# Attention output through DRAM instead of TensorE transposes, and a new order of key and query blocks in the ring

### What does this kernel compute?

```python
q = rope((x @ Wq).reshape(b, s, 32, 16).transpose(0, 2, 1, 3))
k, v = ...                         # 8 kv heads in layer 0, 32 in layer 1
scores = einsum('bkgqd,bkmd->bkgqm', q, k) / sqrt(16)
scores = where(tril, scores, -inf)
attn = softmax(scores, axis=-1)
out = einsum('bkgqm,bkmd->bkgqd', attn, v)
return out.transpose(...).reshape(b, s, 512) @ Wo
```

### Which lines change?

The transpose of a unit's output on TensorE, its ring entry, the reciprocals on 128 partitions and the scaling by VectorE go away. Instead SyncE stores the copied outputs and sums to DRAM (four transfers a unit), loads the outputs back into the freed columns of `units` with head and dimension on the partitions, and the sums packed over 128 partitions. VectorE inverts the packed sums at key block 12 of the following unit, SyncE stores them and loads them back repeated over the 16 rows of each head, and GpSimd multiplies once for every two units. The output projection reads the result as its transposed operand directly, so its gathers, transposes and copies go away; the last unit's path runs at the start of that stage. The ring order becomes query, key, key, query. The value matmuls come after the even key blocks, four blocks behind instead of two, and always directly after a key block.

```diff
-VALUES_AFTER = 2
+VALUES_AFTER = 4
-OUT_AT = 6
-COPY_AT = [2 * HALF_DONE[0] + 2 + VALUES_AFTER, 3]
+INVERT_AT = 12
+PACKED = GH * SEQ // P
+COPY_AT = [2 * HALF_DONE[0] + 2 + VALUES_AFTER, VALUES_AFTER + 1]
+def pack_sums(sp, scratch, spread, units, unit, pair, parity, loaded):
+    heads = scratch[3][bass.ds(unit, 1), :, :, :]
+    values = heads[:, :, 0:HD, :].rearrange("a j d t -> (a j) d t")
+    sums = heads[:, :, HD:VW, :].rearrange("a j o (n w) -> (a j) (o n) w", w=PACKED)
+    sp.dma_start(spread[:, SEQ:SEQ + PACKED], sums).then_inc(loaded, 16)
+    sp.dma_start(pair_columns(units, pair, pair_rows(parity)), values).then_inc(loaded, 16)
+def invert_sums(nc, spread, ready):
+    nc.vector.reciprocal(spread[:, SEQ + PACKED:], spread[:, SEQ:SEQ + PACKED]).then_inc(ready, 1)
+def store_inverse(sp, scratch, spread, unit, stored):
+    rows = scratch[4][bass.ds(unit, 1), :, :].rearrange("a j (n w) -> (a j n) w", w=PACKED)
+    sp.dma_start(rows, spread[:, SEQ + PACKED:]).then_inc(stored, 16)
+def spread_inverse(sp, scratch, spread, unit, parity, loaded):
+    rows = scratch[4][bass.ds(unit, 1), :, :].rearrange("a j t -> (a j) t").unsqueeze(1).broadcast_to([GH, HD, SEQ])
+    sp.dma_start(spread[pair_rows(parity), 0:SEQ], rows).then_inc(loaded, 16)
+def scale_out(pool, spread, units, pair, scaled):
+    at = pair_columns(units, pair, slice(0, P))
+    pool.tensor_tensor(at, at, spread[:, 0:SEQ], ALU.mult).then_inc(scaled, 1)
...
             for i in range(NK):
-                out.append(("k", i, 0))
                 ahead = v + 1 + (i + LEAD) // NQ
-                if ahead < UNITS:
-                    out.append(("q", (i + LEAD) % NQ, ahead - v))
-                if outputs and i == OUT_AT:
-                    out.append(("o", 0, -1))
+                pair = [("q", (i + LEAD) % NQ, ahead - v), ("k", i, 0)]
+                out += [e for e in (pair if i % 2 == 0 else pair[::-1]) if e[0] == "k" or ahead < UNITS]
...
+                for i in range(2 * SETS):
+                    load(six * 2 * SETS + SETS + i, i % SETS)
+                    store(six * 2 * SETS + i)
+                    pack(six * 2 * SETS + i, six * SETS + i // 2, i % 2)
+                    shift(six * 2 * SETS + 2 + i, (2 + i) % SETS)
+                    finish(six * 2 * SETS + i, six * SETS + i // 2, i % 2)
...
-            def out_turn(v, banks):
-                pe.wait_ge(out_copied, 2 * v)
-                for qt in range(TPB):
-                    mm = nc.tensor.transpose(banks[:, qt // 4, qt % 4 * P:(qt % 4 + 1) * P], sums[:, qt * P:(qt + 1) * P], k.ident[:, :])
-                mm.then_inc(out_turned, 1)
...
-                    after = order[pos + 1][0] if pos + 1 < len(order) else "k"
-                    step = max(n for kd, n, _ in order[:pos + 1] if kd == "k")
-                    if after == "k":
-                        done = step - 1 - VALUES_AFTER
+                    if kind == "k":
+                        done = i - VALUES_AFTER
...
-                if h == 0 and not first(v):
-                    act.wait_ge(out_turned, v)
+                if h == 0 and not first(v):
+                    act.wait_ge(out_stored, 64 * v)
...
-            def scale(v, banks):
...
+            def invert(v):
+                dve.wait_ge(sums_loaded, 32 * (v + 1))
+                if not first(v):
+                    dve.wait_ge(inverse_stored, 16 * v)
+                invert_sums(nc, spread, inverse_ready)
...
-                        mm = nc.tensor.matmul(tail["banks"][t % tail["depth"]][:, :], r["xT"][:, kt, t * P:(t + 1) * P], w["o"][:, kt, :],
-                                              start=(kt == 0), stop=(kt == KT - 1))
-                    mm.then_inc(tail["y_ready"], 1)
-                    if not last or t + 2 < TPC:
-                        pe_turn(k, pe, r, *later(c, t, 2))
+            for n in range(NT):
+                b, tile = divmod(n, TPB)
+                if n == TPB:
+                    pe.wait_ge(last_scaled, 1)
+                tail_free(pe, tail, "normalized", n // TPC, n % TPC)
+                for kt in range(KT):
+                    turned = units[:, 2 * (b * KT + kt):2 * (b * KT + kt) + 2, :].rearrange("p a n -> p (a n)")
+                    mm = nc.tensor.matmul(tail["banks"][n % tail["depth"]][:, :], turned[:, tile * P:(tile + 1) * P], w["o"][:, kt, :],
+                                          start=(kt == 0), stop=(kt == KT - 1))
+                mm.then_inc(tail["y_ready"], 1)
```

More of the change, by code:

```diff
@@ L483, in placed, with pair_columns, pair_rows, attend @@
     return out
-def attend(k, layer, kv_heads, scratch, units):
+def pair_columns(units, pair, rows):
+    return units[rows, bass.ds(2 * pair, 2), :].rearrange("p a n -> p (a n)")[:, 0:SEQ]
+def pair_rows(unit):
+    return slice(unit % 2 * HR, (unit % 2 + 1) * HR)
+def pack_sums(sp, scratch, spread, units, unit, pair, parity, loaded):
[15 more added lines that the diff above has]
+    pool.tensor_tensor(at, at, spread[:, 0:SEQ], ALU.mult).then_inc(scaled, 1)
+def attend(k, layer, kv_heads, scratch, units, spread):
     nc = k.nc
@@ L490, in attend @@
     KP = max(1, GV // 2)
-    q_parts, k_parts, shift_rows = scratch
+    q_parts, k_parts, shift_rows, out_rows, inverse_rows = scratch
     HP = HD * GH
@@ L573, in shift, with store, pack, finish @@
                     sp.dma_start(q_stack[slot][at, :, :].bitcast(F32), by_pair[e, :, :, :]).then_inc(shift_loaded[slot], 16)
+            def store(v):
+                sp.wait_ge(out_copied, 2 * v + 2)
+                for j in range(GH):
+                    sp.dma_start(out_rows[bass.ds(v, 1), j, :, :].rearrange("a r t -> (a r) t"), sums[32 * j:32 * j + VW, :]).then_inc(out_stored, 16)
+            def pack(v, pair, parity):
+                sp.wait_ge(out_stored, 64 * (v + 1))
+                sp.wait_ge(v_staged, 2 * pair + 2)
+                pack_sums(sp, scratch, spread, units, v, pair, parity, sums_loaded)
+            def finish(v, pair, parity):
+                sp.wait_ge(inverse_ready, v + 1)
+                store_inverse(sp, scratch, spread, v, inverse_stored)
+                sp.wait_ge(inverse_stored, 16 * (v + 1))
+                if parity == 0:
+                    sp.wait_ge(spread_free, pair + 1)
+                spread_inverse(sp, scratch, spread, v, parity, inverse_spread)
             load(0, 0)
@@ L579, in _ @@
             shift(1, 1)
[L580 to L583, removed]
-            load(UNITS - 1, (UNITS - 1) % SETS)
-            shift(UNITS - 2, (UNITS - 2) % SETS)
-            shift(UNITS - 1, (UNITS - 1) % SETS)
+            with sp.Fori(0, (UNITS - 4) // (2 * SETS)) as six:
+                for i in range(2 * SETS):
[4 more added lines that the diff above has]
+                    finish(six * 2 * SETS + i, six * SETS + i // 2, i % 2)
+            load(UNITS - 1, (UNITS - 1) % SETS)
+            for v in range(UNITS - 4, UNITS - 1):
+                store(v)
+                pack(v, v // 2, v % 2)
+                if v + 2 < UNITS:
+                    shift(v + 2, (v + 2) % SETS)
+                finish(v, v // 2, v % 2)
+            store(UNITS - 1)
+            sp.wait_ge(out_stored, 64 * UNITS)
+            sp.wait_ge(sums_loaded, 32 * (UNITS - 1))
+            sp.wait_ge(inverse_spread, 16 * (UNITS - 1))
         @block.gpsimd
@@ L608, in mask, with scale @@
                                                pattern=[[0, 2], [1, P]], channel_multiplier=-1).then_inc(diagonals_masked, 1)
+            def scale(pair):
+                pool.wait_ge(sums_loaded, 64 * (pair + 1))
+                pool.wait_ge(inverse_spread, 32 * (pair + 1))
+                pool.sem_inc(spread_passed, 1)
+                scale_out(pool, spread, units, pair, spread_free)
+            pool.sem_inc(spread_free, 1)
             for u in range(2):
                 stage(u, u)
[L612 to L618, removed]
-                mask(v, v * NS)
-                if v + 2 < UNITS:
-                    stage(v + 2, (v + 2) % SETS)
+            for v in range(2):
+                mask(v, v * NS)
+                stage(v + 2, (v + 2) % SETS)
+            with pool.Fori(0, (UNITS - 4) // (2 * SETS)) as six:
+                for i in range(2 * SETS):
+                    mask(six * 2 * SETS + 2 + i, (2 + i) * NS)
+                    stage(six * 2 * SETS + 4 + i, (4 + i) % SETS)
+                    if i % 2:
+                        scale(six * SETS + i // 2)
+            for v in range(UNITS - 2, UNITS):
+                mask(v, v * NS)
+            scale(UNITS // 2 - 2)
+            pool.wait_ge(spread_free, UNITS // 2)
         MASKS_TO = [sum(PAIRS * sum(kb * P == a for kb, a, _ in KEY_SLOTS[t]) for t in range(s + 1)) for s in range(NS)]
@@ L627, in counted @@
             kind, i, ahead = e
-            return {"k": NK, "q": NQ, "o": 1}[kind] * (v + ahead) + i + 1
+            return {"k": NK, "q": NQ}[kind] * (v + ahead) + i + 1
         def freed(pe, v, order, before, pos):
@@ L635, in freed @@
```

(91 more changed lines are left out.)

16 lines of the change are left out of this document (6 added, 10 removed).

### What does the profiler show before the change?

How to read it: one execution, slowest core, us unless ns; L and a number is a source line. 1 busy time by engine, 2 the same in 40 slices (tenths; PEclk the granted TensorE clock), 3 DMA queues, 4 the chain that set the end, 5 groups by cost and what they waited for, 6 DMA issues and landing times. The chain is left out here.

```text
span 2153.5 us, 33387 instructions
## 1 busy us (share of the span) xinstructions
PE 1861.7 (86%) x11120; PEld 883.9 (41%) x11120; DVE 1198.5 (56%) x2014; ACT 810.6 (38%) x1022; POOL 458.9 (21%) x841
## 2 busy tenths in 40 slices
PE   6958878888888897999598888888875899999998
PEld 3534434344434454444244343334332444444443
DVE  5677877676753554556678776778469331010101
ACT  2105655555675343110056555656732211110100
POOL 3302212112121212233021121222245420000000
PEclk9968998898999898999679999999988899999999
DMA  7333321212300000223544334334042210000000
GB/s 286 117 84 47 48 48 25 47 29 43 48 4 1 0 0 20 88 98 118 69 62 62 52 44 62 51 45 61 4 145 79 71 42 20 0 20 0 19 0 20
DMA packets 57872, 111.84 MB, mean 52 GB/s; under 512 B 19687, under 2 KB 20727, under 8 KB 57224
## 3 DMA queue, kind: packets, MB, share of 16 engines
q1 hardware_dynamic: 54104, 98.81, 22.5%
q0 software_dynamic: 2048, 9.51, 1.5%
q10 hardware_dynamic: 1584, 1.57, 0.2%
HBM read 77.36 MB, written 32.51 MB: 51 GB/s over the span
## 5 line engine op out<-in xcount | busy, mean ns | idle before, releaser
L765 ACT ACTIVATE att_probs<-banks 128x1024 f32<-128x1024 f32 x576 | 568.0, 1024 | 476.9 <-PE banks L670 476.2
L809 DVE TENSOR_REDUCE att_chunk_max<-banks 128x2 f32<-128x1024 f32 (+2 forms) x640 | 626.8, 1009 | 201.2 <-PE banks L660 115.9
L650 PE MATMUL banks<-att_k_stack,att_q_stack 48*128 48x512 f32 (+3 forms) x1536 | 333.6, 441 | 146.6 <-ACT att_probs L765 94.8
L607 POOL TENSOR_SCALAR_AFFINE_SELECT att_probs<-att_probs 128x256 f32<-128x256 f32 x512 | 198.9, 406 | 839.0 <-ACT att_probs L765 831.8
L692 PE MATMUL banks<-att_probs,att_v_unit 128*17 128x512 f32 (+3 forms) x3072 | 319.1, 511 | 7.6 <-ACT att_probs L765 3.4
L670 PE MATMUL banks<-att_q_stack,att_k_stack 50*128 50x512 f32 (+3 forms) x1536 | 287.6, 417 | 35.7 <-issue 19.6
L1417 PE MATMUL banks<-ffn_xT,w_gate_up 128*128 128x512 f32 (+1 forms) x704 | 304.7, 595 | 0.7 <-ACT ffn_xT L232 0.7
L650 PEld LDWEIGHTS banks<-att_k_stack,att_q_stack 48*128 48x128 f32 x1536 | 162.5, 207 | 232.0 <-ACT att_probs L765 143.9
L670 PEld LDWEIGHTS banks<-att_q_stack,att_k_stack 50*128 50x128 f32 x1536 | 136.8, 197 | 263.5 <-issue 137.1
L1417 PEld LDWEIGHTS banks<-ffn_xT,w_gate_up 128*128 128x128 f32 (+1 forms) x704 | 132.6, 189 | 171.7 <-issue 170.7
L369 PE MATMUL banks<-proj_xT,w_front 128*128 128x512 f32 x416 | 187.5, 604 | 5.8 <-ACT proj_xT L232 5.8
(11 more groups left out here) (123 smaller groups left out, 1566.8 us busy)
## 6 DMA issues: line engine op xcount, KB each, us to landing
att_q_stack<-q_parts SPq DMA_DIRECT2D x192, 128.0 KB, 4.6
q_parts<-proj_parts SPq DMA_DIRECT2D x32, 512.0 KB, 2.8
att_k_stack<-k_parts SPq DMA_DIRECT2D x96, 128.0 KB, 6.6
k_parts<-proj_parts SPq DMA_DIRECT2D x20, 512.0 KB, 2.7
att_k_stack<-k_parts SPq DMA_DIRECT2D x96, 64.0 KB, 4.2
gate_up_room<-in_qweight_gu SPq DMA_DIRECT2D x8, 688.0 KB
x<-in_x SPq DMA_DIRECT2D x4, 1024.0 KB, 11.2
out<-x SPq DMA_DIRECT2D x16, 256.0 KB, 2.0
```

The source lines that it names most:

```text
L607: pool.affine_select(out=block, in_=block, compare_op=ALU.is_ge, fill=0.0, base=0, pattern=[[0, 2], [1, P]], channel_multiplier=-1).then_i ...
L650: mm = nc.tensor.matmul(banks[:, e, at:at + b - a], q_stack[slot][rows, p, qt * P:(qt + 1) * P], k_stack[slot][rows, p % KP, a:b], start=T ...
L765: nc.scalar.activation(probs[(c * NS + s) % PROB_SETS][p][:, :, :], ring[(begin + pos) % RING][:, :, :], ACT.Exp, scale=1 / HD ** 0.5).the ...
L809: r = nc.vector.reduce_max(tile[:, 2 * p:2 * p + 2, to:to + 1], banks[:, :, at:at + b - a], AX.X)
```

### How fast was the old version?

| | us |
|---|---|
| median of the runs | 2149.63 |
| profiled execution, its own time | 2155.21 |
| its span | 2153.5 |
| TensorE busy | 1861.7 (86%) |
| VectorE busy | 1198.5 (56%) |
| ScalarE busy | 810.6 (38%) |
| GpSimd busy | 458.9 (21%) |
| TensorE busy in 1250 to 1300 us (attention, layer 1) | 42.99 |
| VectorE busy in the same stretch | 39.98 |
| ScalarE busy in the same stretch | 31.81 |
| VectorE busy in 1600 to 1650 us (output projection, layer 1) | 46.68 |
| 352 matmuls of the down projection (L1431), 128 rows by 512 columns | 153.7 |
| 26 copies of out and sums (L755) in 1100 to 1500 us | 15.5 |

### What was predicted before the run?

Attention was taken as bound by a chain through the three-bank ring, with no engine full. Savings of 29 + 14 + 10 - 4 = 49 us gave 2101 us, between 2070 and 2133 us.

### Faster or slower?

Run time went up by 17.0%.

The changed kernel took 2512.52 us (median of four runs, 2504.86 to 2524.56) against 2149.76 us, a ratio of 1.170 (1.164 to 1.175): 363 us slower. The prediction was 2101 us, between 2070 and 2133.

A forecast was written before the change was run, and what follows sets the result against it.

The forecast's parts named there:

- The stores, loads and spreads through DRAM run beside the work, on the DMA queue: In attention, the output's DRAM transfers were claimed to overlap other work; only 4 us was charged, at the attentions' ends.
- the ends of attention: At each attention's end, the last store and load were estimated to cost 4 us, subtracted from the gain.
- The gain without the path: Gains before the 4 us cost: 29 us and 14 us in attention, 10 us in layer 0's output projection.
- the new order: In attention's ring, two query blocks side by side were to save 0.05 us a cycle, 14 us.
- The removed transposes, scaling and gathers: In attention, 29 us saved over 32 units; in layer 0's output projection, 10 us without gathers, transposes and copies.
- the half that was assumed: In attention, about half of 1.10 us transposes and 0.85 us scaling wait counted as hidden, leaving 0.9 us a unit.
- The output stages: Output projection: layer 0 saves 6 us on matmuls and some 4 us at the start; layer 1 saves 0 us.
- The way to the other side that was named: In attention, adjacent queries delay following key blocks, 0.3 us a cycle, 86 us lost, about 2200 us; slower: chance 0.10.

### Why was the prediction wrong?

The main cause of the measured outcome: each unit (four heads of one batch) stores its heads in four transfers of 17 rows, and these ran on one of the 16 DMA engines, row after row, so that 272 KB took 12.5 us, with work that doesn't need them waiting behind. Cut into transfers of 16 rows and one of the four sums, with the same bytes, the kernel took 2213.1 us instead of 2512.5. With the loads and the spreading of the inverses widened too it took 2161.7 us. Together that is 351 us of the 363 us lost.

| | us | less than the line above |
|---|---|---|
| changed kernel | 2512.5 | |
| store in transfers of 16 rows | 2213.1 | 299.4 |
| loads and spread of the inverses widened as well | 2161.7 | 51.4 |
| output path left out for 14 units of 16 | 2106.0 | 55.7 |
| the kernel before | 2149 to 2150 | |

The stretch from 1100 to 1500 us of the kernel before, attention of layer 1 (busy us of TensorE, weight loads, VectorE, ScalarE and GpSimd, granted clock, DMA share, GB/s):

```profile
1100.00:1500.00 400.00, 341.32 (x3406) 161.20 (x3406) 305.63 (x362) 240.02 (x258) 86.60 (x217) 0.97 0.42 55
```

Point by point:

- **"The stores, loads and spreads through DRAM run beside the work, on the DMA queue", with 4 us in the sum for the ends of attention: this step failed.** It named no length for one unit's chain and nothing that waits for it. Room there was: the DMA share of the kernel before is 0.42 in the row above. With the path left out for 14 units of 16 the kernel takes 2106 us, so the path cost 406 us. Nothing in the trace before held a transfer of 17 rows, but the diff did. The Trainium skill, page "DMA: Bandwidth & Descriptors", section "Why a DMA increments its semaphore by 16 and not by 1", says that a transfer is split over the largest number of engines, up to 16, that divides the sizes of the outermost dimensions (of size above one) of both sides. By that rule 17 rows get one engine, and a transfer whose outer dimension is the four heads gets four. The trace agrees: while the store ran, its rows of 4 KB followed one another every 0.156 us and never two at once, and the DMA share was 0.04 to 0.08; in pieces of 16 rows up to 13 ran at once, and the same rows took 3.4 us. The load of the values, with the four heads as its outer dimension, brought 64 rows in 4.1 us, and widened in 1.3 us.
- **What the wait does.** VectorE waited 9.7 us a unit before the reciprocal of the sums (96.8 us in ten units) with the next reductions behind it, and the blocks share three pairs of PSUM banks, so TensorE finds none free once they are full. ScalarE waited as well, 3.1 us a unit (31.3 us in ten), to copy over the buffer under store, with an exp behind the copy. In one unit TensorE stopped 1.4 us after VectorE's last reduction and waited first 3.7 us for ScalarE's exp and then 5.3 us for VectorE's reduction. Putting the reciprocal five key blocks later took VectorE's wait away and saved only 60 us (2452.4 us, one run): ScalarE then waited 5.9 us each time (53.4 us in nine), and TensorE for stacks that stood behind the path in the same queue. The length of the chain was at fault, more than the place of one wait.
- **What the clock adds.** In that unit TensorE idled for most of 1511 to 1523 us, and its granted clock stood at 0.50 until about 1530, so value matmuls that took 1.06 us took 1.91 us. Over 1300 to 1700 us the clock was 0.71 to 0.78 in each stretch of 100 us, where the kernel before had 0.97 over 1100 to 1500. A unit took about 41 us (from reciprocal to reciprocal, 1479.96 to 1521.41) where 400 us had held 13 units before, 30.8 us each. How much of the 363 us is the clock's and how much the waits' was not separated.
- **The gain without the path: near in size, with both its terms mis-sized.** It was put at 43 us in attention and 10 us in the output stage of layer 0, 53 us in all. Without the path the kernel gained 44 us by the medians; by the profiled executions, 52 us apart, 48 us came from the two attentions and 6 us from between them. That the sum came near is partly luck, as two errors went against each other. But the new order, put at 14 us, measured 30 us: in the changed kernel, where nothing stalled, a cycle took 3.04 us (value matmuls at 1496.01, 1499.04 and 1502.08) against 3.13 and 3.42 us before (1263.53, 1266.66, 1270.08). Not every cycle was shorter: without the path, two cycles beside masked queries took 3.53 and 3.38 us (1339.05, 1342.58, 1345.96). A possible reason for the gain is that queries with masks no longer stand between an exp and the value matmuls; that is argued from the timelines, and only the 30 us are measured. The removed transposes, scaling and gathers, put at 39 us, or 35 us with the 4 us for the ends of attention taken off, measured 13 us, net of the path of the last two units of each layer, which was still in place. More of them may have been hidden than the half that was assumed; how much that path costs was not measured.
- **The output stages.** The stage between the two attentions ("between") grew by 7 us instead of falling by 10, as the projection may start only when the last unit's slow store has ended (in layer 1 issued at 1894.52, the first projection matmul at 1911.61; in layer 0, after the last value matmul at 809.4, TensorE was busy 0.2 us in 810 to 820 us and 1.5 us in 820 to 830). In layer 1 the stage behind attention ("end") grew by 21 us where 0 was forecast: SyncE stores and loads the last unit before it issues the loads of the packed weights, at 1920.44, 28 us after the last value matmul, where it was 4 us before (1567.89 after 1563.5). That the unpacking behind these loads carries the delay to the end is argued from this. With widened transfers the two stages took 388.9 and 591.4 us against 395.6 and 590.0.
- **The way to the other side that was named was not the one that came.** Adjacent queries that hold up the keys were to give 2200 us. With the 16-row store the new and the old order came out alike (2213.1 and 2209.7 us), and without the output path the new order was faster (2106.0 against 2136.4 us).

What remains, 56 us between widened transfers and no path, is settled in part. VectorE's maximum over 128x16 took 1.6 to 2.1 us in place of 0.17 in 12 of the 32 units, when it met GpSimd's multiplication of 2.4 us: 25.3 us against 5.6 us over the span, so 20 us more of VectorE's time. The kernel with widened transfers, without the multiplication and beside it (GpSimd's started at 1301.35):

```profile
1273.53 0.17 DVE L884 TENSOR_TENSOR att_chunk_max<-att_chunk_max 128x16 f32<-128x16 f32 x1
...
1301.84 1.92 DVE L884 TENSOR_TENSOR att_chunk_max<-att_chunk_max 128x16 f32<-128x16 f32 x1
```

How the rest divides between the store's round trip (5.4 and 9.4 us from the first store, at 1266.18 and 1294.47, to the load that waits for it, right behind the loads of the stacks), the clock (0.92 against 0.94 in 1110 to 1500 us) and the longer queue of SyncE was not tried. Nor was a single transfer of all 128 rows as the store.

### What carries over to other kernels?

Before you count a transfer as running beside the work, write down its chain (issue, landing, the next issue) and every engine that waits for a link of it in program order, and hold the chain against the slack. Look at the outer dimension of each new transfer: rows in pieces of 16 ran up to 13 at once here, while heads stored as 17 rows in one piece cost this kernel 299 us; cut the odd row off. Where a queue is in order, a slow link is paid by everything behind it, so moving one wait later only finds the next.

### What did the runs show of the hardware that was not expected?

- Four transfers of 17 rows of 4 KB took 12.5 us from the last issue, about 22 GB/s together. All four went one after another through one DMA engine, a row every 0.156 us (26 GB/s), so issuing four transfers gave no overlap. The same bytes in pieces of 16 rows and 4 rows took 3.4 us, and were waited for 1.6 us after the last issue where no other loads were in the queue.
- A stall of the feeding engine costs twice: after waits of 3.7 and 5.3 us, with 2.6 us of work between them, TensorE stood at the lower granted clock (0.50) and ran at it for about 7 us after work resumed at 1522.95.
- A VectorE operation on two SBUF inputs waited for GpSimd's multiplication: 1.6 to 2.1 us in place of 0.17 us, with GpSimd's operation at 1466.36 for 2.36 us and VectorE's at 1466.64 for 2.12 us in the changed kernel. Reductions from PSUM that ran beside the first 0.4 to 0.8 us of it kept their 1.22 us. The Trainium skill, page "GPSIMD Engine Reference", section "Specifications", says that GpSimd shares its SBUF interfaces with VectorE and that they contend where VectorE has two SBUF inputs; the trace agrees, with these numbers.
